# One-hot pieces made a value tile ahead, group products placed later, and another home for value staging

**Profile.** The page is one execution under the profiler, slowest core; times in us unless marked ns, Lnnn a source line. Parts: engine busy times, 40 slices in busy tenths (PEclk is TensorE's granted clock), DMA queues, the critical chain, the costliest instruction groups (busy, mean ns, idle before and its releaser), DMA issues.

```text
span 1598.8 us, 20036 instructions
## 1 busy us (share of the span) xinstructions
PE 1474.1 (92%) x7751; PEld 1342.7 (84%) x7751; DVE 822.9 (51%) x1516; ACT 512.3 (32%) x600; POOL 182.4 (11%) x183
## 2 busy tenths in 40 slices
PE   6998998998989989899999999999999939999996
PEld 4777898888888888889999999999877738998885
DVE  6454556576665766663266622345576634444330
ACT  3332243333433334333212213332211125454441
POOL 0111210101001010100000000000000252322321
PEclk9999999999999999999999999999999958999998
DMA  9754422312313223737624204232355468889764
GB/s 329 223 115 97 82 46 55 65 62 35 74 46 73 63 35 74 246 136 190 178 78 129 65 27 120 75 94 62 109 165 155 129 158 223 199 209 232 175 153 81
DMA packets 97187, 194.33 MB, mean 122 GB/s; under 512 B 31716, under 2 KB 62427, under 8 KB 95374
## 3 DMA queue, kind: packets, MB, share of 16 engines
q1 hardware_dynamic: 76324, 145.83, 30.4%
q0 software_dynamic: 20768, 47.22, 16.5%
HBM read 129.78 MB, written 73.13 MB: 127 GB/s over the span
## 4 chain that ended last, share of the span: by engine, by line
PE 77%; DVE 10%; ACT 6%; issue 3%; DMA 2%; POOL 0%; SPq 0%; POOLq 0%; ACTq 0%; DVEq 0%
PE slot L1700 24%; PE slot L1777 12%; PE slot L1856 7%; PE slot L1929 6%; PE slot L1897 5%; PE slot L1674 4%; PE slot L1661 4%; PE kvb L1929 3%; PE slot L1842 3%; PE kvb L1819 2%; PE slot L1912 1%; DMA mix_d<-mixn 1%; PE lsb L1804 1%; PE slot L1804 1%; PE kvb L1582 1%
## 5 line engine op out<-in xcount | busy, mean ns | idle before, releaser
L1700 PE MATMUL slot<-big_hi,slab_h 128*128 128x418 f32 x768 | 197.5, 365 | 7.0 <-DVE big_lo L1122 1.9
L1700 PE MATMUL slot<-big_lo,slab_h 128*128 128x418 f32 x768 | 192.5, 359 | 0.0
L1700 PE MATMUL slot<-big_hi,slab_l 128*128 128x418 f32 x768 | 191.1, 357 | 0.0
L1700 PEld LDWEIGHTS slot<-big_hi,slab_h 128*128 128x128 f32 x768 | 141.1, 191 | 13.5 <-DVE qp_l L1385 4.4
L1700 PEld LDWEIGHTS slot<-big_hi,slab_l 128*128 128x128 f32 x768 | 147.9, 193 | 2.6
L1700 PEld LDWEIGHTS slot<-big_lo,slab_h 128*128 128x128 f32 x768 | 147.3, 192 | 2.3
L798 POOL DMA_DIRECT2D adj_d<-stage x80 | 67.2, 840 | 557.6 <-ACT stage L878 369.6
L1777 PE MATMUL slot<-adj,xs_h 125*128 125x418 f32 x480 | 118.2, 354 | 0.8 <-DVE ztmp L1122 0.5
L1777 PE MATMUL slot<-adj,xs_l 125*128 125x418 f32 x480 | 117.4, 353 | 0.0
L1777 PEld LDWEIGHTS slot<-adj,xs_h 125*128 125x128 f32 x480 | 90.4, 189 | 2.2 <-DVE ztmp L1122 0.7
L1777 PEld LDWEIGHTS slot<-adj,xs_l 125*128 125x128 f32 x480 | 90.5, 189 | 1.2
(11 more groups left out here) (303 smaller groups left out, 2933.8 us busy)
## 6 DMA issues: line engine op xcount, KB each, us to landing
slab_raw<-slabs_dram SPq DMA_DIRECT2D x40, 512.0 KB, 3.8
ws_raw<-w_dram SPq DMA_DIRECT2D x36, 512.0 KB
adj_d<-stage POOLq DMA_DIRECT2D x81, 117.2 KB, 3.1
w_raw<-w_dram SPq DMA_DIRECT2D x9, 1024.0 KB
adj_d<-eye_dram POOLq DMA_DIRECT2D x1, 6250.0 KB, 25.6
raw<-adj_d SPq DMA_DIRECT2D x3, 1828.8 KB
dx<-x_dram SPq DMA_DIRECT2D x10, 448.0 KB
xn_d<-dx SPq DMA_DIRECT2D x10, 448.0 KB
```

The source lines that it names most:

```text
L1700: mm = ten.matmul(ps[:, 512 * q:512 * q + CW], w[a][:, kt, :], big[b][:, kt, CW * q:CW * q + CW], start=(kt == 0 and c == 0), stop=(kt == ...
```

**Old kernel.**

| what | value |
|---|---|
| median of 3 runs | 1601.18 us (1600.67 to 1601.89) |
| profiled execution | 1600.47 us, span 1598.8 us |
| TensorE, VectorE, ScalarE, GpSimd busy | 92%, 51%, 32%, 11% |
| granted clock, mean | 0.973 |
| granted clock in 300 to 330, 420 to 450, 510 to 540, 630 to 660 us | 0.94, 0.95, 0.94, 0.94 |
| granted clock in 130 to 170 us | 0.91 |
| value tiles, first to last matmul | 15.09 to about 164 us |
| one accumulation step of a projection (nine matmuls) | about 1.73 us |

**Task.**

```python
xn = layernorm(x)                                   # x: 1250 x 1024
# graph convolutions: two layers, agg = segment_sum((xw)[src] * norm, dst), 40000 edges
# attention by 256 relu features, 16 heads of 64:
q, k, v = xn @ Wq, xn @ Wk, xn @ Wv
qp, kp = relu(q @ proj), relu(k @ proj)
attn = (qp @ (kp.T @ v)) / (qp @ kp.sum(0) + 1e-8)
x = x + gnn(xn, src, dst) + attn @ Wo + bo
x = x + experts(layernorm(x))                       # 8 experts, top 2, 1250 tokens
```

**Patch.** Pieces of a value tile's first two groups are made in the tile before; groups stand behind steps 2, 5 and 7 of a value tile (before: 1, 3, 6) and behind step 5 of a query projection with one group (before: 0), and ScalarE copies them later in its order. The first value staging buffer lies where the second raw weight slab lies, whose first load is then issued after the value stores. The first value copy no longer waits for the keys (the second does). A square root of no use to the result is placed first on ScalarE, and one weight split goes ahead of the second tile's normalization.

```diff
--- before.py
+++ after.py
@@ -85,35 +85,38 @@
 
 WITHIN = groups_within()
 LN_TILES = ((0, 1), (1, 2), (2, 4), (4, 6), (6, 8), (8, 10))
-PARTS = {0: (), 1: (0,), 4: (3, 4, 6, 7), 6: (2, 3, 5, 6)}
-V_PARTS = (1, 3, 6)
+PARTS = {0: (), 1: (5,), 4: (3, 4, 6, 7), 6: (2, 3, 5, 6)}
+V_PARTS = (2, 5, 7)
 NDX = 4
 
 
 def steps():
 
-    def with_split(key, then=[]):
+    def with_split(key, then=[], copied=4):
 
         n = SLAB[key] + 1
         o = [("P", n)] if n < len(SLABS) else []
         inside = WITHIN[key][:4]
-        o += [("EO", g) for g in inside] + [("E", g) for g in inside] + then + [key]
-        return o + [("EO", g) for g in WITHIN[key][4:] if key[0] == "K"]
+        o += [("EO", g) for g in inside] + [("E", g) for g in inside[:copied]] + then
+        o += [("E", g) for g in inside[copied:]] + [key]
+        return o + [("EO", g) for g in WITHIN[key][4:]]
 
     ln = lambda *tiles: [("LN", i) for i in tiles]
     wv = lambda *kts: [("WV", kt) for kt in kts]
-    o = ln(0) + [("LNS", 0), ("LNB", 0)] + wv(0) + [("XT", 0)] + wv(1, 2, 3) + ln(1) + [("LNS", 1), ("LNB", 1)]
-    o += wv(4, 5, 6, 7)
+    o = ln(0) + [("LNS", 0), ("LNB", 0)] + wv(0) + [("XT", 0)] + wv(1, 2, 3) + ln(1) + [("LNS", 1)] + wv(4)
+    o += [("LNB", 1)] + wv(5, 6, 7)
     for i in range(NT):
-        g = WITHIN[("V", i)]
-        o += [("EO", n) for n in g] + [("E", n) for n in g[:2]]
+        g, behind = WITHIN[("V", i)], WITHIN.get(("V", i + 1), [])
+        o += [("EO", n) for n in g[2:]] + [("E", n) for n in g[:1]]
         o += [("XT", i + 1)] if i + 1 < NT else []
-        o += [("E", n) for n in g[2:]]
+        o += [("E", n) for n in g[1:2]]
         if i == 0:
             o.append(("BASE",))
         if i % 2 == 0 and i + 2 < NT:
             o += ln(i + 2, i + 3) + [("LNS", i // 2 + 2)]
+        o += [("EO", n) for n in behind[:2]]
         o.append(("V", i))
+        o += [("E", n) for n in g[2:]]
         if i + 2 < NT:
             o.append(("LNB", i + 2))
         o += {0: [("BASE2",)], 5: [("WR",)], 7: [("P", 0)], 8: [("MP",)]}.get(i, [])
@@ -134,7 +137,7 @@
         behind = WITHIN[("K", p + 1)][4:]
         o += [("AT", p, 0), ("QP", p, 1, 0), ("EP", behind[0]), ("E", behind[0])]
         o += [("QP", p, 1, 1), ("EP", behind[1]), ("E", behind[1])]
-        o += with_split(("Q", p + 1), [("AT", p, 1)]) + [("RC", p)]
+        o += with_split(("Q", p + 1), [("AT", p, 1)], copied=0) + [("RC", p)]
     for f in range(KD):
         if f == KD - 1:
             o += [("DT",), ("ZP", 1, 0)]
@@ -319,7 +322,7 @@
                  at(f"wv_{'hl'[q]}{kt}", homes[2 * kt + q], [128, D], F32R)[:, :] for q in range(2)]
                 for kt in range(KD)]
         wv_raw = [at(f"wv_raw{kt}", BIG + 20480 if kt == KD - 1 else homes[2 * kt + 1], [128, D]) for kt in range(KD)]
-        vs = [at(f"vs{n}", R + 4096 * n, [T, D]) for n in range(2)]
+        vs = [at(f"vs{n}", (BIG + 4096, R)[n], [T, D]) for n in range(2)]
 
         grp_i = at("grp_i", R, [NG, GC * CH], I32)
         grp_f = at("grp_f", R + 2016, [NG, GC * CH])
@@ -605,8 +608,7 @@
             sp.dma_start(key_iota[:, :], keys).then_inc(lanes_in, 16)
             sp.dma_start(turn_no[:, :], turns).then_inc(lanes_in, 16)
             sp.dma_start(wr_raw[:, :], wr).then_inc(const_in, 16)
-            for n in range(2):
-                sp.dma_start(slab_raw[n][:, :], slabs[n]).then_inc(slab_landed[n], 16)
+            sp.dma_start(slab_raw[0][:, :], slabs[0]).then_inc(slab_landed[0], 16)
             sp.dma_start(rows[:, :], feat_rows).then_inc(rows_in, 16)
             sp.wait_ge(proj_zeroed, 1)
             for h in range(2):
@@ -661,6 +663,7 @@
                     if i == NT - 1:
                         for n in range(2):
                             sp.wait_ge(v_stored[n], LAND * NT // 2)
+                        sp.dma_start(slab_raw[1][:, :], slabs[1]).then_inc(slab_landed[1], 16)
                         load_v(0)
                 elif k[0] == "KC":
                     if k[1] + 1 < PAIRS:
@@ -893,6 +896,7 @@
                     a, b = LN_TILES[k[1]]
                     if k[1] == 0:
                         act.wait_ge(memset_done, 5)
+                        act.activation(std[:T, NT - 1:NT], eps[:T, :], ACT.Sqrt)
                     act.wait_ge(ln_var, k[1] + 1)
                     act.activation(std[:T, a:b], l2mv[:, 2 * a + 1:2 * b:2], ACT.Sqrt, bias=eps[:T, :]
                                    ).then_inc(ln_std, 1)
@@ -983,7 +987,7 @@
                     copy(big[0][:, :, T * i:T * i + T], blocks(ps, KD, T, 128)).then_inc(act_done, 1)
                 elif kind == "V":
                     i = k[1]
-                    if i == 0:
+                    if i == 1:
                         act.wait_ge(keys_ready, 1)
                     if i >= 2:
                         act.wait_ge(v_stored[i % 2], LAND * (i // 2))
```

**After the run.** The kernel now needs 1.8% less time.

| | before | changed |
|---|---|---|
| median of 4 runs | 1600.93 us (1597.43 to 1601.89) | 1573.05 us (1568.8 to 1573.46) |
| ratio, 95% interval | | 0.9818 (0.9802 to 0.9834) |
| profiled execution, span | 1600.47 us, 1598.8 us | 1573.46 us, 1571.8 us |
| TensorE busy | 1474.1 us, 92% | 1465.8 us, 93% |
| granted clock, mean | 0.973 | 0.973 |

The kernel is 27.9 us faster; 1571 us was forecast. TensorE's work is the same 7751 matmuls.

A forecast was written before the change was run, and what follows sets the result against it. TensorE was taken to bound the changed stretch, busy 92% of the span, losing time to late one-hot pieces and the lowered clock. Gains 26 + 13 less 9 make 30 us, so 1601 - 30 = 1571 us, range 1562 to 1583.

The forecast's parts named there:

- The main cause: Seven query projections after the first: group product behind the sixth step finds pieces ready; 19.4 us of waits, about 26 us with clock.
- The clock: Query projections: matmuls at the lower clock after some waits, four 30 us stretches at 0.94 or 0.95, worth 6 to 7 us.
- Value tiles: Value tiles: pieces made a tile ahead, first copy freed of the keys, early table load; gain about 13 us.
- The late slab: First key projection: second slab's load behind the value stores delays its first group; loss 6 us wait, about 3 us clock.
- later stages are bound by TensorE and shift as a whole: Stages after the changed stretch: TensorE bounds them, so they move as a whole; no separate size given.
- the two gains: Query projections about 26 us and value tiles about 13 us, both counted as won.
- The strongest way to the other side: Moved query groups meet the same VectorE lag later, late slab costs more than value tiles give; 1606 us, slower 0.03.

**Why the prediction was nearly right, and which step of it failed.**

A pair here is one of the eight pairs of heads, each with a key and a query projection, and a pair's mark is its first relu product that waits 0.7 us for VectorE. Each projection has eight steps over the features.

**The main cause** of the gain is where the product of a group of edges stands in the seven query projections after the first. Behind the first of the eight steps TensorE stood 2.77 us each time until VectorE had made the one-hot pieces; behind the sixth it does not wait. That was forecast as 19.4 us of waits and 6.5 us of half clock, about 26 us. With this part alone the kernel took 1577.53 us against 1601.54, and the time from the first to the last pair fell from 466.87 to 439.94 us, which is 26.9 us. Nothing else in the change gives that: with the query groups put back and all the rest changed, the kernel took 1592.91 us, and that stretch 468.18 us.

**The clock** was counted rightly within 1 us: 7.5 of the 26.9 us are more than the waits' own 19.4 us. Behind four of the seven waits groups of three matmuls took 1.25 us where 0.73 is usual, and the four stretches of 30 us in which these waits lie had a granted clock of 0.94 or 0.95; in the changed kernel every stretch of 30 us from 240 to 660 us shows 1.00. The step from pair to pair shows the price: where half clock followed the wait it was 4.5 us longer than in the changed kernel (67.45 against 62.92 us, for one), where it did not 3.0 us (65.94 against 62.97). At the full clock groups of three matmuls follow each other every 0.58 us, behind these waits every 1.04 us. The Trainium skill, page "TensorE: Matmul & The Clock Gate", part 1, says that a gate passes either half or all of the 2.4 GHz pulses, by how busy the array was; by that rule, the trace agrees.

**Value tiles.** Forecast: 13 us from pieces made a tile ahead, the first copy freed of its wait for the keys, and an early table load. Up to the first key projection 13.7 us were won: 1.3 us at the first transposes (9.57 against 10.85 us), 5.7 us by the third tile's (36.52 against 42.22), the rest where waits for pieces of 0.7 to 3.0 us went away. One new wait of 2.23 us came in the fourth tile, with lower clock behind it; in three other kernels with the same value part that wait was 1.0 to 1.3 us and 16.1 to 16.5 us were won up to the same place.

**The late slab.** The load of the second weight slab was moved behind the value stores. Forecast: 6 us of wait and 3 us of clock in the first key projection. The wait was 4.97 us, with half clock behind it; a wait of 1.87 us in the first query projection went away, and from the first key projection to the first pair's mark 5.7 us were lost (6.7 to 7.0 us in the three other kernels with the late slab and the same value part). The load is only part of this. With the slab loaded at the start again and the first value copy waiting for the keys again, the wait of 4.97 us was gone, but the first query projection waited 3.83 us, and of the 5.7 us lost in this stretch 3.6 stayed. Under the load lay the chain of accumulating transfers, one every 3.7 to 4.0 us, with ScalarE's copies and the key projection's own copy behind it. The forecast named only the first of the two.

**The step that failed** was "later stages are bound by TensorE and shift as a whole". They did until the last pair, where 34.95 us had been won, and 6.7 us were lost before the output projection. The last group's product and copy now come later within the query projection, so the two 1680 KB transfers of zeros that GpSimd issues behind it, formerly issued 12 us before the loads of the attention output, run beside them. The loads took 17.7 us to land where 9.2 us was usual, the attention store behind them 19.3 us (before 13.6), and TensorE waited 6.50 us, with half clock after it. With the two transfers moved behind the output projection the wait was gone and all of the 6.7 us with it, and the kernel took 1565.62 us, 7.4 us less; with the query groups 7 us earlier, behind the second step, the wait was 2.75 us and 3.75 of the 6.7 us came back. The Trainium skill, page "DMA: Bandwidth & Descriptors", section "Issuing engines are not separate DMA queues", says that transfers started by SyncE, ScalarE or GpSimd run on the same 16 DMA engines and interleave; the trace agrees, as SyncE's loads took nearly twice as long beside GpSimd's transfers.

That the sum came out (1571 forecast, 1573.05 measured) is in part luck, because errors met: the collision of 6.7 us was missed and 1.3 us more went behind the start of the output projection, while the loss in the first key projection was taken 3.3 us too high and the two gains 1.6 us too low. The strongest way to the other side, that the moved groups meet the same lag later, did not occur: in the third pair their pieces were made 9 us before they were wanted.

**Open.** From the start of the output projection to the end the profiled executions differ by 4 us (899.0 to 903.1 us) among kernels that are the same there, or nearly so, and up to the first pair's mark kernels that are the same differ by 1.8 us. Differences of a few us between kernels can't be put down to an edit from the medians alone. Whether the accumulating chain would still cap the gain with ScalarE's copies in another order was not tried.

**What to carry to other kernels.**

A product of another stream woven into a long accumulation should stand as late as its operands' lag needs, and no later: here a place 5 us later (behind the second step and the attention product) removed the waits of 2.77 us as fully as the place behind the sixth step, 440.1 and 439.9 us from first to last pair, and the later place pushed what follows the stream into a transfer that mattered. When a stage moves, look at what its end triggers, bulk transfers nobody waits for above all, and at which loads they will meet. Before a late load is blamed for a whole loss, ask what stands right behind it: with the load early again 3.6 of the 5.7 us stayed, by the chain behind it. And compare marks along the trace, not the medians alone: of the 7.3 us by which the kernel with the earlier query groups was faster only 3.75 lay where the edit acts.

**What the runs showed of the hardware.**

Two bulk writes of 1680 KB from GpSimd's queue raised the median landing time of 627 KB loads on SyncE's queue from 9.2 to 17.7 us. The issuing engine showed it too: beside these writes one issue on SyncE took 5.35 us, where 0.3 to 0.6 us is usual and 1.52 us was the longest with the writes moved away.

A TensorE wait of 2.75 us before the output projection was followed by three matmuls in 0.84 us, one of 6.50 us by three in 1.41 us. Of the seven waits of 2.77 us in the kernel before, four were followed by half clock and three were not, so the price of a wait of that length varied, 4.5 or 3.0 us.
